# Clearing a scratch buffer in 24 pieces and moving layer norms from VectorE to GpSimd beside an attention

**Profiler page.** One profiled execution on the slowest core, in us unless ns is written; L12 is line 12 of the kernel. 1 busy time (PEld: TensorE's weight loads), 2 busy tenths in 40 slices (PEclk: granted clock), 3 DMA queues, 4 the chain that ended last, 5 costly groups with the idle time before them and its releaser, 6 DMA issues. The chain is left out here.

```text
span 1916.0 us, 35033 instructions
## 1 busy us (share of the span) xinstructions
PE 1811.5 (95%) x11168; PEld 1541.4 (80%) x11168; DVE 1549.3 (81%) x2629; ACT 1366.4 (71%) x2744; POOL 1207.7 (63%) x1536
## 2 busy tenths in 40 slices
PE   7999969999999999998986999999999999999897
PEld 5888758888887888877875888888888888888775
DVE  8999849899999999976568777777777877777775
ACT  6788747877777878874665777777777777777674
POOL 5666625656565677543565877777777777777731
PEclk9999979999999999999998999999999999999898
DMA  2122942212122222312300000000000000100000
GB/s 64 46 53 51 74 67 53 51 46 51 39 48 48 56 62 57 99 63 66 107 26 24 3 2 12 1 11 0 11 0 11 0 11 0 69 1 1 1 1 22
DMA packets 74786, 67.37 MB, mean 35 GB/s; under 512 B 30400, under 2 KB 53824, under 8 KB 74400
## 3 DMA queue, kind: packets, MB, share of 16 engines
q1 hardware_dynamic: 72160, 60.59, 14.4%
q0 software_dynamic: 2496, 5.15, 0.8%
HBM read 23.95 MB, written 9.25 MB: 17 GB/s over the span
## 5 line engine op out<-in xcount | busy, mean ns | idle before, releaser
L799 ACT ACTIVATE a_pth<-ps_t 128x512 fp32r<-128x512 f32 x512 | 279.4, 600 | 127.2 <-PE ps_t L675 126.8
L2194 DVE TENSOR_REDUCE a_negmax<-ps_s 128x1 f32<-128x1024 f32 x256 | 312.4, 1220 | 64.1 <-PE ps_s L1982 61.2
L904 DVE TENSOR_REDUCE a_negmax<-ps_s 128x1 f32<-128x1024 f32 x256 | 312.9, 1223 | 57.2 <-PE ps_s L737 47.3
L2116 ACT ACTIVATE a_p<-ps_s,a_negmax 128x1024 f32<-128x1024 f32 x256 | 286.7, 1120 | 97.2 <-DVE a_negmax L2194 96.1
L865 DVE TENSOR_TENSOR a_ptl<-ps_t,a_pth 128x512 fp32r<-128x512 f32 x512 | 327.7, 682 | 10.2 <-ACT a_pth L799 10.0
L977 POOL TENSOR_SCALAR a_p<-a_p,a_rsum 128x1024 f32<-128x1024 f32 x256 | 289.4, 1130 | 54.0 <-POOL a_rsum L973 54.0
L2297 POOL TENSOR_TENSOR a_p<-a_p 128x1024 f32<-128x1024 f32 x128 | 306.9, 2398 | 10.7
L973 POOL TENSOR_TENSOR a_rsum<-a_sum,minus_one 128x1 f32<-128x1 f32 x256 | 141.0, 551 | 266.2 <-ACT a_p L831 265.0
L831 ACT ACTIVATE a_p<-ps_s,a_negmax 128x1024 f32<-128x1024 f32 x256 | 288.7, 1128 | 3.3 <-DVE a_negmax L904 3.3
L675 PEld LDWEIGHTS ps_t<-ident_r,a_pr 128*128 128x128 f32 x2048 | 201.1, 140 | 45.3 <-issue 17.1
L736 PE MATMUL ps_s<-a_kh,a_q 128*128 128x512 f32 x512 | 201.3, 393 | 24.9 <-DMA a_kh<-a_kh 22.5
(11 more groups left out here) (322 smaller groups left out, 4146.0 us busy)
## 6 DMA issues: line engine op xcount, KB each, us to landing
a_q<-a_kh SPq DMA_DIRECT2D x62, 128.0 KB, 2.2
a_q<-a_kl SPq DMA_DIRECT2D x62, 128.0 KB, 2.4
a_kh<-a_kh SPq DMA_DIRECT2D x62, 128.0 KB, 2.2
a_kl<-a_kl SPq DMA_DIRECT2D x62, 128.0 KB, 2.3
a_w_raw<-in_l_w SPq DMA_DIRECT2D x8, 384.0 KB, 3.1
f_xs_rows<-f_zero SPq DMA_DIRECT2D x4, 736.0 KB, 19.1
f_raw<-in_ffn_w SPq DMA_DIRECT2D x2, 1408.0 KB, 7.6
f_xs<-f_xs_rows SPq DMA_DIRECT2D x2, 1235.0 KB, 9.1
```

The lines of the kernel that those rows point to most:

```text
L799: act.activation(a0_pth[g // 4 % 2][a0_pt_part(g, half)], ps_t[:, half, :].rearrange("p (t c) -> p t c", c=P), ACT.Copy)\
L904: dve.tensor_reduce(a0_negmax[:, s % 4:s % 4 + 1], ps_s[:, s % 2, :, :], AX.XY, ALU.max, negate=True)\
L2116: act.activation(a1_p[s % 4][m][:, :], ps_s[:, m, :, :], ACT.Exp, bias=a1_negmax[:, s % 2, m:m + 1], accum_out=a1_sum[:, s % RING, m:m + 1 ...
L2194: dve.tensor_reduce(a1_negmax[:, s % 2, m:m + 1], ps_s[:, m, :, :], AX.XY, ALU.max, negate=True)\
```

**Old kernel.**

| what | value |
|---|---|
| time, median of 3 runs | 1914.23 us (1914.16 to 1916.04) |
| profiled execution, its own time | 1917.77 us |
| its span | 1916.0 us |
| PE busy | 1811.5 us (95%) |
| DVE busy | 1549.3 us (81%) |
| ACT busy | 1366.4 us (71%) |
| POOL busy | 1207.7 us (63%) |
| mean granted TensorE clock | 0.985 |

**Reference program.**

```python
x = x + _layernorm(_L0_attn_ref(_layernorm(x), W_qkv, W_out))      # 16 heads of 64
x = x + _layernorm(_L0_ffn_ref(_layernorm(x), ...))                # 8 experts, top 2, plus a shared one
x = x + _layernorm(_L1_attn_ref(_layernorm(x), ...))               # 8 heads, two softmaxes each
x = x + _layernorm(_L1_ffn_ref(_layernorm(x), ...))

# _L0_attn_ref: weights = softmax(q @ k / 8); attn = weights @ v; attn.reshape(...) @ W_out
# _L0_ffn_ref:  normed = h * rsqrt(mean(h * h) + 1e-08) * norm_weight
#               probs = sigmoid(normed @ router_w.T); scores, idx = top_k(probs, 2)
#               routed = sum over the two experts of weight * (relu(normed @ ew1 + eb1) @ ew2 + eb2)
```

**Modification.** The clearing is cut into 24 transfers of up to six blocks of 128 rows each, three in each of the bodies 4 to 11, and they are issued behind the copies of the body's first half. In the norms beside the first attention, VectorE keeps the statistics, in three pieces; GpSimd does the subtraction and scaling, the residual addition and the low half of the turned tokens. The routing, placing, words and weights of the first half of the tokens are cut into finer pieces over more slots, and the first scatter moves from slot 2 of body 12 to slot 4. The functions for the second half of the tokens have the same work in more parts, called one behind the other.

```diff
+        def stats_part(dve, n, par, src, part):
+
+            if part < 2:
+                for i in range(2 * part, 2 * part + 2):
+                    ins = dve.bn_stats(stats[:, par, i, :], src(i))
+                if part:
+                    ins.then_inc(S["dve_step"], 1)
+                    dve_steps.next()
+            else:
+                dve.wait_ge(S["dve_step"], dve_steps.base + dve_steps.n)
+                for i in range(TPC):
+                    ins = dve.bn_aggr(mv[:, par, i, :], stats[:, par, i, :])
+                ins.then_inc(S["norm_var"], 1)
+
+        def apply_part(pool, n, par, src, dst, part):
+            if part == 0:
+                pool.wait_ge(S["norm_rstd"], n + 1)
+            for i in range(2 * part, 2 * part + 2):
+                ins = pool.tensor_scalar(dst(i), src(i), mv[:, par, i, 0:1], rstd[:, par, i:i + 1],
+                                         ALU.subtract, ALU.mult)
+            return ins
...
-        A0_TURNS = {(1, 7): ("x", 2), (2, 5): ("x", 3), (9, 5): ("turn", 0), (9, 9): ("logits", 0), (10, 5): ("turn", 1),
-                    (10, 9): ("logits", 1), (11, 5): ("prefix", 0)}
+        A0_TURNS = {(1, 13): ("x", 2), (2, 7): ("x", 3), (9, 5): ("turn", 0), (9, 9): ("logits", 0), (10, 5): ("turn", 1),
+                    (10, 9): ("logits", 1), (11, 15): ("prefix", 0)}
...
-        A0_DVE = {(1, 0): ("x_stats", 2), (1, 5): ("x_norm", 2), (1, 7): ("x_lo", 2),
-                  (1, 13): ("x_stats", 3), (2, 2): ("x_norm", 3), (2, 5): ("x_lo", 3),
-                  (8, 6): ("norm", 0, 0), (8, 9): ("norm", 1, 0), (8, 11): ("norm", 2, 0), (8, 13): ("norm", 3, 0),
-                  (9, 0): ("norm", 4, 0), (9, 5): ("norm", 0, 1), (9, 7): ("turn", 0), (9, 9): ("norm", 1, 1),
-                  (9, 13): ("norm", 2, 1), (9, 15): ("norm", 3, 1), (10, 2): ("norm", 4, 1), (10, 7): ("turn", 1),
-                  (10, 11): ("route", 0), (10, 13): ("route", 1), (10, 15): ("route", 2), (11, 0): ("route", 3),
-                  (11, 5): ("place", 0), (11, 7): ("place", 1), (11, 9): ("words", 0), (11, 13): ("words", 1),
-                  (12, 0): ("weights",)}
+        A0_DVE = {(1, 0): ("x", 2, 0), (1, 5): ("x", 2, 1), (1, 7): ("x", 2, 2), (1, 13): ("x_lo", 2),
+                  (1, 15): ("x", 3, 0), (2, 0): ("x", 3, 1), (2, 2): ("x", 3, 2), (2, 7): ("x_lo", 3),
+                  (8, 5): ("y", 0, 0, 0), (8, 6): ("y", 0, 0, 1), (8, 7): ("y", 0, 0, 2),
+                  (8, 13): ("y", 0, 1, 0), (8, 14): ("y", 0, 1, 1), (8, 15): ("y", 0, 1, 2),
+                  (9, 0): ("y", 1, 0, 0), (9, 5): ("y", 1, 0, 1), (9, 7): ("y", 1, 0, 2),
+                  (9, 13): ("y", 1, 1, 0), (9, 15): ("y", 1, 1, 1), (10, 0): ("y", 1, 1, 2),
+                  (10, 11): ("route", 0), (10, 13): ("route", 1), (10, 14): ("route", 2), (10, 15): ("route", 3),
+                  (11, 0): ("route", 4), (11, 5): ("route", 5), (11, 7): ("route", 6), (11, 9): ("route", 7),
+                  (11, 13): ("route", 8), (11, 15): ("place", 0), (12, 0): ("place", 1), (12, 2): ("place", 2),
+                  (12, 5): ("words", 0), (12, 6): ("words", 1), (12, 7): ("words", 2),
+                  (12, 9): ("weights", 0), (12, 11): ("weights", 1)}
...
+                if kind == "x":
+                    c, part = at
+                    if part == 0:
+                        dve.wait_ge(S["x_loaded"][c], 16)
+                    stats_part(dve, NORM_IN + c, c, lambda i: tile(X, c * TPC + i), part)
                 elif kind == "x_lo":
                     x_lo(dve, *at)
-                elif kind == "norm":
-                    stage, c = at
-                    if stage == 0:
-                        dve.wait_ge(S["a0_out_added"], 2 * (PAIRS - 1) + c + 1)
-                    y0_norm(dve, stage, c)
-                elif kind == "turn":
-                    f0_dve_turn(dve, *at)
+                elif kind == "y":
+                    y0_stats(dve, *at)
...
-        A0_POOL = {(1, 2): ("rstd", NORM_IN + 2, 2), (1, 15): ("rstd", NORM_IN + 3, 3), (3, 2): ("const",),
-                   (8, 8): ("rstd", NORM_A0, 0), (8, 15): ("rms", NORM_A0 + 1, 0),
-                   (9, 7): ("rstd", NORM_A0 + 2, 1), (10, 0): ("rms", NORM_A0 + 3, 1)}
-        A0_SCATTER = (12, 2)
+        A0_POOL = {(1, 8): ("rstd", NORM_IN + 2, 2), (1, 10): ("x", 2, 0), (1, 11): ("x", 2, 1),
+                   (2, 3): ("rstd", NORM_IN + 3, 3), (2, 4): ("x", 3, 0), (2, 5): ("x", 3, 1), (3, 2): ("const",),
+                   (8, 8): ("rstd", NORM_A0, 0), (8, 10): ("y", 0, 0, 0), (8, 11): ("y", 0, 0, 1), (8, 12): ("add", 0),
+                   (9, 0): ("rms", NORM_A0 + 1, 0), (9, 1): ("y", 0, 1, 0), (9, 2): ("y", 0, 1, 1), (9, 7): ("lo", 0),
+                   (9, 8): ("rstd", NORM_A0 + 2, 1), (9, 10): ("y", 1, 0, 0), (9, 11): ("y", 1, 0, 1), (9, 12): ("add", 1),
+                   (10, 1): ("rms", NORM_A0 + 3, 1), (10, 2): ("y", 1, 1, 0), (10, 3): ("y", 1, 1, 1), (10, 7): ("lo", 1)}
+        A0_SCATTER = (12, 4)
...
+                elif kind == "x":
+                    c, part = at
+                    pool.wait_ge(S["x_turned"], c - 1)
+                    ins = apply_part(pool, NORM_IN + c, c, lambda i: tile(X, c * TPC + i), lambda i: tile(xst[c % 2], i), part)
+                    if part:
+                        ins.then_inc(S["xst_ready"], 1)
+                elif kind == "y":
+                    y0_apply(pool, *at)
+                elif kind == "add":
+                    y0_add(pool, *at)
+                elif kind == "lo":
+                    f0_dve_turn(pool, *at)
...
-                if m == 4:
-                    f0_clear_rows(sp)
                 for i in range(2):
                     place(m, i)
+                for i in range(3 * (m - 4), 3 * (m - 3)):
+                    if 0 <= i < len(CLEAR):
+                        f0_clear_rows(sp, i)
...
+        def y0_stats(dve, c, second, part):
+
+            src = X if second else Y
+            if part == 0:
+                if second:
+                    dve.wait_ge(S["y0_added"], c + 1)
+                else:
+                    dve.wait_ge(S["a0_out_added"], 2 * (PAIRS - 1) + c + 1)
+            stats_part(dve, norm_a0(c, second), c, lambda k: tile(src, c * TPC + k), part)
+
+        def y0_apply(pool, c, second, part):
+
+            src = X if second else Y
+            staged = lambda k: f0_staged[c][:, k:k + 1, 0:D]
+            if second and part == 0:
+                pool.wait_ge(S["y0_added"], c + 1)
+            ins = apply_part(pool, norm_a0(c, second), c, lambda k: tile(src, c * TPC + k), staged, part)
+            if part:
+                ins.then_inc(S["xst_ready" if second else "y0_applied"], 1)
+
+        def y0_add(pool, c):
+            xc = X[:, c * TPC:(c + 1) * TPC, :]
+            pool.wait_ge(S["y0_applied"], c + 1)
+            pool.tensor_tensor(xc, xc, f0_staged[c][:, :, 0:D], ALU.add).then_inc(S["y0_added"], 1)
...
-            if part < 3:
-                k = part // 2
...
+                step(dve.tensor_tensor(f0_one[:, 0, t, :], tmp, over_e(f0_idx[0]), ALU.is_equal))
                 step(dve.scalar_tensor_tensor(out=prob, in0=f0_one[:, 0, t, :], scalar=-4.0, in1=prob,
                                               op0=ALU.mult, op1=ALU.add))
-            if part == 3:
+            elif part == 6:
+                step(dve.tensor_tensor(f0_one[:, 1, t, :], tmp, over_e(f0_idx[1]), ALU.is_equal))
                 step(dve.tensor_tensor(taken[:, 2:GT + 2, :], f0_one[:, 0, t, :], f0_one[:, 1, t, :], ALU.add))
+            elif part == 7:
                 step(dve.tensor_tensor(a[:, 4:, :], taken[:, 1:GT + 2, :], taken[:, 0:GT + 1, :], ALU.add))
                 step(dve.tensor_tensor(b[:, 4:, :], a[:, 4:, :], a[:, 2:GT + 3, :], ALU.add))
...
-        def f0_clear_rows(sp):
-
-            sp.wait_ge(S["f0_const"], 2)
-            for g in range(NG):
-                rows = xs_dram[g].rearrange("(n p) d -> p n d", p=P)
-                sp.dma_start(rows[:, :, D:ROW], f0_tail[:, :, :]).then_inc(S["f0_zeroed"], 16)
-                for part in (slice(0, D // 2), slice(D // 2, D)):
-                    zero = f0_zero[:, :].rearrange("p (a d) -> p a d", a=1).broadcast_to([P, NB, D // 2])
-                    sp.dma_start(rows[:, :, part], zero).then_inc(S["f0_zeroed"], 16)
+        CLEAR = [(g, part, n) for g in range(NG) for part in range(3) for n in range(0, NB, 6)]
+
+        def f0_clear_rows(sp, i):
+
+            g, part, n = CLEAR[i]
+            blocks = slice(n, min(n + 6, NB))
+            rows = xs_dram[g].rearrange("(n p) d -> p n d", p=P)
+            if i == 0:
+                sp.wait_ge(S["f0_const"], 2)
+            if part == 2:
+                src, cols = f0_tail[:, blocks, :], slice(D, ROW)
+            else:
+                src = f0_zero[:, :].rearrange("p (a d) -> p a d", a=1).broadcast_to([P, blocks.stop - n, D // 2])
+                cols = slice(part * D // 2, (part + 1) * D // 2)
```

(47 more changed lines are left out.)

**Forecast.** TensorE was taken to bound the first attention, with VectorE close behind and holding it back beside norms and routing. Clearing 22.5 + 1.8 = 24.3 us plus 3 us gave 27 us less: 1887 us, range 1880 to 1894 us.

**Effect.** Change in run time: -1.6%.

The changed kernel took 1885.02 us (median of 4 runs, 1884.38 to 1885.51), the kernel before 1915.13 us in the same comparison (1914.16 to 1916.07): 30.1 us less, a ratio of 0.9843 with a 95% interval of 0.9826 to 0.9860. The profiled execution of the changed kernel took 1885.51 us and its span is 1883.7 us, at a mean granted TensorE clock of 0.989. The two spans differ by 32.3 us, since the profiled execution of the kernel before was 2.6 us above its median.

The account below looks back on a forecast made before the run.

Parts of the forecast that it names:

- the wait of 22.5 us: First attention, body 4: TensorE idles 22.50 us until 258.34 us behind clearing transfers ahead of copies; expected to go whole.
- the low clock behind it: Body 4, after the pause: TensorE clock 0.91 over the next 20 us, worth about 1.8 us, expected to go.
- the order of the queue: SyncE queue, body 4: six clearing transfers stand ahead of query and key copies; first copy blocked 7.91 us, keys issued 251.24.
- the place before or behind the copies: SyncE queue: with transfers behind the copies, three to a body, each batch has many slots before the next copy.
- The second part: Beside norms and routing: relieving VectorE, busy 19.37 of 20 us, where it holds TensorE back; some 3 us gained.
- the move to GpSimd: Norms: scalings taking 3.8 + 3.7 us of VectorE go to GpSimd, which has room at 10.80 us of 20.
- A wait of VectorE for GpSimd's residual addition: Norms: VectorE waits for the addition one slot after GpSimd is given it, giving back some of the 3 us gain.
- Finer routing pieces help: Routing beside the first attention: finer pieces help, counted within the second part's some 3 us, without a size of its own.

**Why the prediction was right.**

**The main cause.** 25.2 of the 33.3 us that the first attention became shorter come from one body: the stretch that held the wait for the keys' copies took 74.2 us before and 49.0 us after. With the clearing alone changed the kernel took 1892.1 us against 1920.3 us beside it, and no other body moved by over 0.1 us. The prediction had put this at 24.3 us, the wait of 22.5 us and 1.8 us for the low clock behind it (granted clock 0.91 over 20 us); both went, as it said, and the clock is 1.00 there now.

**Why the wait went.** The prediction argued from the order of the queue, and the runs bear that out. The six old transfers blocked the SyncE queue's issuing, and the copies stood behind them. Left whole and given one to a body, they cost no more than the 24 pieces (1893.5 us against 1892.1 us); cut into 24 but all issued in body 4, behind the copies of its first half, they made TensorE wait 16.8 us for the next copies, and the kernel took 1912.6 us. Spread but ahead of the copies they did no harm either (1893.5 us). So it is the spreading over bodies that counts, neither the cutting nor the place before or behind the copies, which the prediction had named as part of it. The Trainium skill, DMA: Bandwidth & Descriptors, section "Queues, rings and completion order", says that SyncE's transfers share one row of rings, whose descriptors are taken in order on each DMA engine. The traces agree as far as they go: the first copy behind the six old transfers took 13.2 us from issue to landing, where such a copy takes 2.2 us at the median. They add that the issuing itself can be taken up, for 35.6 us when the 24 pieces came at once, with every later transfer behind it.

**What was mis-sized.** The second part, the norms moved to GpSimd and the finer pieces, was predicted at 3 us and is 8.1 us in the traces' attention (33.3 - 25.2). By times, it gave 9.1 us where it was the only change (1911.3 us against 1920.3 beside it), and the changed kernel's 1885.0 us lies 7.0 us below that with the clearing alone, from another set of runs. Three things in that step were off:

- The norms of the input in bodies 1 and 2 were left out of the sum; they give 2.4 us.
- The norms in bodies 8 to 10 give 5.8 us. With the fine pieces kept but their work given back to VectorE, 2.9 us of that stay in the attention, so it is as much the cutting (and the slots that come with it) as the move to GpSimd, while the prediction spoke mainly of the move. Both halves are from one trace each, and the time did not change measurably (1885.6 us against 1885.1). A wait of VectorE for GpSimd's residual addition, which the prediction set against the gain, is not among VectorE's waits there, where only ScalarE and TensorE are named.
- "Finer routing pieces help" was wrong: with the routing coarse and where it was, the kernel took 1885.4 us against 1885.1 us. The stretch from body 10 to 11 became 1.4 us shorter and the two behind it 1.6 us longer. Cutting finer started more of this work while GpSimd scaled: eleven of its 41 VectorE instructions took over 0.5 us and ended within 0.1 us of the end of a scaling, against seven before, and all 41 took 16.5 us instead of 12.7.

**What partly evened it out.** In the traces the three layers behind took 1.2 us more after the change. No instruction of those layers changed beyond its order of parts, and across the traces of this study they took between 1062.6 and 1065.2 us. The granted clock is 0.83 there in some stretches of 10 us that had it at 1.00 before, and higher than before in others (0.92 against 0.83), so that the clock is the cause is not shown. The profiled execution of the kernel before also lay 2.6 us above its median, so the traces differ by 32.3 us and the medians by 30.1. That the total came within 2 us of the 1887 us predicted is therefore partly luck: the second part brought 5 us more than its 3, and these two took some 3 us back. The kernel before also has a wider spread between sets of runs (1912.9 to 1920.3 us) than the changed one (1885.0 and 1885.1 us), so the gain is itself known to some us only; beside the 1912.9 us it was 27.9 us.

**What to carry to other kernels.**

Look at what stands ahead of an urgent copy in its queue: bulk transfers that nobody waits for belong spread over the time in which the queue is idle, a batch at a time that is done well before the next urgent copy. Whether they were cut smaller or stood in front of a copy with slack mattered little here. Where small work rides beside a loop that two engines already fill, cutting it to fit the slots can be worth as much as giving it to another engine (2.9 us each in the attention here). Then choose the place within the slot by what the other engine is doing. VectorE's extra pieces stood behind the row maximum, where GpSimd is scaling; moved behind VectorE's subtraction for the low halves of the turned weights, from body 8 on and with no work removed, they let the kernel take 1878.8 us instead of 1885.0, and 5.0 us of that are in the attention. Cutting the routing finer without that gave nothing.

**What the runs showed of the hardware.**

**VectorE waits inside an instruction for GpSimd.** Adding a constant to a 128 x 64 tile takes VectorE 0.18 us when GpSimd is idle and 1.08 us when it starts behind a 1.13 us scaling of GpSimd's; an addition of two 128 x 8 tiles takes 0.16 or 0.91 us. A maximum over 128 x 64 takes 0.21 us in either kernel, in the changed one while GpSimd scales. No wait is listed for the longer ones: the time is counted as VectorE's busy time, so a busy engine was partly a blocked one, and a mean that is several times larger than that of like instructions gives it away. The Trainium skill, SBUF — State Buffer, section "Who interferes with whom", states this rule: an instruction of VectorE with two inputs in SBUF, or a tensor_scalar in a mode with two ports, contends with GpSimd, and whichever starts second blocks until the first is done, while a reduction never does. The traces agree in all three; they do not show the mode.

**A transfer of tiny elements takes far longer than its bytes suggest.** A clearing transfer of 6 KB, two numbers for each of 768 rows, took 3.1 us from issue to landing, one of 192 KB 5.2 us (the changed kernel's transfers, median; each time includes the wait behind others of its batch):

```profile
f_xs_rows<-f_zero SPq DMA_DIRECT2D x12, 192.0 KB, 5.2
...
f_xs_rows<-f_tail SPq DMA_DIRECT2D x6, 6.0 KB, 3.1
```

Both have 768 elements, one for each row, of 8 or of 256 bytes: with a thirty-second of the bytes the transfer still took 0.6 of the time. The packets themselves show the same without the waits: a batch of 2176 elements of 8 bytes moved in 1.7 us in one body and 2.5 us in another, one of 2176 elements of 256 bytes in 3.5 us.
